# The epsilon of three layer norms as a constant third group of batch-norm statistics, in a decoder layer on eight cores

**Trace summary.** The page is one execution under the profiler, slowest core; times in us unless marked ns, Lnnn a source line. Parts: engine busy times, 40 slices in busy tenths (PEclk is TensorE's granted clock), DMA queues, the critical chain, the costliest instruction groups (busy, mean ns, idle before and its releaser), DMA issues.

```text
span 115.0 us, 3378 instructions; the slowest of 8 cores (114.4 to 115.0 us)
## 1 busy us (share of the span) xinstructions
PE 102.6 (89%) x1419; PEld 82.7 (72%) x1419; DVE 90.8 (79%) x182; ACT 69.3 (60%) x127; POOL 37.8 (33%) x64
## 2 busy tenths in 40 slices
PE   6979999999999979999979989999998998999900
PEld 2259997789777869666669855569665997999800
DVE  4497899988968884899979999987385389659781
ACT  4005976996725786837185896875995636546300
POOL 6170646093740099640060000000071035226231
PEclk9999999999999999999999999999999999999998
DMA  2999950000000000891035000000000000000022
GB/s 76 234 226 325 314 188 14 6 0 3 6 0 11 0 6 6 254 250 48 3 61 221 0 3 0 9 0 1 8 0 0 6 0 0 6 0 0 15 79 91
DMA packets 3647, 7.10 MB, mean 62 GB/s; under 512 B 496, under 2 KB 1584, under 8 KB 3632
## 3 DMA queue, kind: packets, MB, share of 16 engines
q1 hardware_dynamic: 3200, 4.53, 13.4%
q0 software_dynamic: 432, 2.36, 7.1%
HBM read 6.29 MB, written 0.52 MB: 59 GB/s over the span
## 4 chain that ended last, share of the span: by engine, by line
PE 55%; DVE 26%; ACT 8%; DMA 4%; issue 3%; POOL 2%; POOLq 1%; SPq 0%; ACTq 0%
PE psum L504 18%; DVE neg_max L950 10%; PE psum L678 9%; PE psum L742 5%; PE psum L601 4%; ACT probs L835 4%; PE psum L756 4%; DMA probs<-halves_dram 4%; PE psum L658 4%; PE psum L513 4%; DVE bn L1010 2%; DVE r L1023 2%; PE psum L622 2%; PE psum L638 2%; PE psum L661 2%
## 5 line engine op out<-in xcount | busy, mean ns | idle before, releaser
L950 DVE TENSOR_REDUCE neg_max<-psum 128x6 f32<-128x768 f32 (+1 forms) x32 | 33.5, 1085 | 1.5 <-PE psum L638 0.8
L835 ACT ACTIVATE probs<-psum 128x768 f32<-128x768 f32 (+1 forms) x32 | 28.2, 918 | 8.4 <-PE psum L661 7.1
L1100 POOL TENSOR_TENSOR rstd_x<-spread_x,half 128x1 f32<-128x1 f32 x8 | 4.9, 613 | 33.3 <-DVE spread_x L1012 33.3
L1111 POOL TENSOR_SCALAR_AFFINE_SELECT probs<-probs 128x512 f32<-128x512 f32 x16 | 10.1, 641 | 8.0 <-ACT probs L835 7.9
L504 PE MATMUL psum<-w_whole,o_turned 64*128 64x256 f32 x64 | 10.0, 396 | 0.1
L678 PE MATMUL psum<-probs,values_cv 128*32 128x256 f32 x128 | 8.4, 384 | 0.1
L846 ACT ACTIVATE x_in<-psum 128x256 f32<-128x256 f32 x12 | 4.5, 384 | 6.3 <-PE psum L742 3.1
L1104 POOL TENSOR_TENSOR stack_ck<-hidden,stack_q 128x256 fp32r<-128x256 f32 x6 | 4.4, 739 | 10.8 <-ACT stack_q L850 10.8
L992 DVE TENSOR_TENSOR hidden<-x_in,psum 128x256 f32<-128x256 f32 x12 | 4.9, 416 | 3.5 <-ACT x_in L846 3.5
L601 PE MATMUL psum<-projected_hi,select 64*128 64x256 f32 x64 | 7.4, 306 | 0.3 <-DVE projected_lo L937 0.2
L622 PE MATMUL psum<-stack_ck,stack_q 64*128 64x256 f32 x64 | 6.9, 305 | 0.6 <-DVE neg_max L950 0.3
(11 more groups left out here) (136 smaller groups left out, 286.5 us busy)
## 6 DMA issues: line engine op xcount, KB each, us to landing
gate_up<-gate_up_dram POOLq DMA_DIRECT2D x2, 768.0 KB, 7.3
down_w<-down_dram POOLq DMA_DIRECT2D x1, 768.0 KB, 5.6
o_un<-x_turned_dram SPq DMA_DIRECT2D x2, 256.0 KB, 4.5
probs<-halves_dram SPq DMA_DIRECT2D x2, 256.0 KB, 4.6
r<-ctx_turned_dram SPq DMA_DIRECT2D x2, 256.0 KB, 8.9
x<-blocks_dram SPq DMA_DIRECT2D x2, 256.0 KB, 9.9
x_in<-x_dram SPq DMA_DIRECT2D x1, 512.0 KB, 10.9
w_whole<-blocks_dram SPq DMA_DIRECT2D x2, 256.0 KB, 11.0
```

Of the source, the lines that this page charges most:

```text
L835: nc.scalar.activation(probs[:, slot:slot + 2, 0:width], two_banks(step)[:, :, 0:width], ACT.Exp, scale=CROSS_SCALE if what[0] == "c" else ...
L950: nc.vector.tensor_reduce(of_both, two_banks(step)[:, :, 0:(512 if what[0] == "c" else 3 * P)] .rearrange("p i (t k) -> p i t k", t=blocks ...
L1111: nc.gpsimd.affine_select(out=on_diagonal, in_=on_diagonal, compare_op=ALU.is_ge, fill=0.0, base=0, pattern=[[0, 4], [1, P]], channel_mult ...
```

**Old kernel.**

| what | before |
|---|---|
| time, median of 3 (lowest, highest) | 117.02 us (116.89, 118.57) |
| profiled execution, its own time | 116.81 us |
| span of its slowest core (of 8: 114.4 to 115.0) | 115.0 us |
| TensorE busy | 102.6 us (89%) |
| VectorE busy | 90.8 us (79%) |
| ScalarE busy | 69.3 us (60%) |
| GpSimd busy | 37.8 us (33%) |
| chain that ended last | PE 55%, DVE 26%, ACT 8%, DMA 4%, issue 3%, POOL 2% |

**Task.**

```python
def _layernorm(x, axis=-1, eps=1e-05):
    m = jnp.mean(x, axis=axis, keepdims=True)
    v = jnp.var(x, axis=axis, keepdims=True)
    return (x - m) / jnp.sqrt(v + eps)
...
x = _layernorm(x + _L0_attn_ref(x, w_qkv, w_o), axis=-1)                       # causal self attention
x = _layernorm(x + _L0_xattn_ref(x, ctx, ctx, Wq, bq, Wk, bk, Wv, bv, Wo, bo)) # cross attention
x = _layernorm(x + _L0_ffn_ref(x, w_gate, w_up, w_down), axis=-1)              # silu(gate) * up, down
```

**Change tried.** The tile `bn` gets nine numbers for each row of statistics in place of six. The last three are written once, at the start, with count 0, mean 0 and count times variance D * EPS. The aggregation reads all nine, so that its variance is the sum of the three products divided by the total count D, which is the variance plus EPS. The addition of its own is left out with the tile that it wrote, and so is the wait ahead of it; GpSimd reads the variance out of the aggregated pair.

```diff
-        bn = sb("bn", [P, QT, 6])
+
+        bn = sb("bn", [P, QT, 9])
         norms = {name: sb("norm_" + name, [P, TT, 2]) for name in ("x1", "x2", "y")}
-        spread = {name: sb("spread_" + name, [P, TT]) for name in ("x1", "x2", "y")}
...
                     for t in (ident_between, causal, ident, one_row):
                         nc.vector.memset(t[:], 0.0)
+                    nc.vector.memset(bn[:, :, 6:8], 0.0)
+                    nc.vector.memset(bn[:, :, 8:9], D * EPS)
                     nc.vector.memset(half[:], -0.5).then_inc(sem["constants_dve"], 1)
...
-                    own(nc.vector.bn_stats(bn[:, n, :], rows[:, t, :]))
-                    own(nc.vector.bn_aggr(norms[which][:, t, :], bn[:, n, :]))
-                    nc.vector.tensor_scalar(spread[which][:, t:t + 1], norms[which][:, t, 1:2], EPS, None, ALU.add).then_inc(sem["spread"], 1)
+                    own(nc.vector.bn_stats(bn[:, n, 0:6], rows[:, t, :]))
+                    nc.vector.bn_aggr(norms[which][:, t, :], bn[:, n, :]).then_inc(sem["spread"], 1)
...
-                    nc.gpsimd.tensor_tensor(rstds[which][:, t:t + 1], spread[which][:, t:t + 1], half[:], ALU.pow).then_inc(sem["rstd"], 1)
+                    nc.gpsimd.tensor_tensor(rstds[which][:, t:t + 1], norms[which][:, t, 1:2], half[:], ALU.pow).then_inc(sem["rstd"], 1)
```

**Effect.** Faster: a run takes 1.4% less time than it did.

The changed kernel took 115.5 us (median of 6 runs, 115.18 to 115.77). Its ratio to the kernel before is 0.9856, with a 95% interval of 0.9823 to 0.9889: some 1.7 us less, between 1.3 and 2.1. The six runs of the kernel before beside it had a median of 117.91 us, three of them at 118.5 us or more; in a later series of 19 runs it had 117.06 us (116.70 to 117.53).

A forecast was written before the change was run, and what follows sets the result against it. A chain through VectorE and GpSimd holds TensorE up where the change acts; elsewhere TensorE is the limit. Four norms give 1.6 us, less 0.1 and 0.3 us, leaving 1.2 us: 117.02 - 1.2 = 115.8 us, range 115.2 to 116.7.

The forecast's parts named there:

- the right four norms: s0, s1, c1 and the last norm lie on the path: 4 x 0.40 = 1.6 us gained at most.
- The sum of one norm: In each norm on the path, the second tile's power starts about 0.40 us earlier, from 0.18 us and 0.22 us.
- The first term: Second tile's statistics start 0.11 us behind the first aggregation's start in place of 0.29 us: 0.18 us gained.
- The second term: The second tile's own addition goes too, counted from its aggregation's start to the addition's: 0.22 us more.
- What is given back: Gains that a wait on ScalarE or a tile order takes back, above all in c1: 0.3 us off.
- The aggregation of nine: Aggregating nine numbers in place of six costs twelve times some 0.01 us: 0.1 us off.
- The way to the other side: A third group of zero count takes each aggregation from 0.18 to about 0.8 us: 120.4 us; slower by over 2%, chance 0.03.
- both terms: The two deductions from 1.6 us: 0.1 us for aggregating nine numbers, 0.3 us for gains another wait or order takes back.

**Why the prediction was right.**

The prediction was 115.8 us, between 115.2 and 116.7; measured were 115.5 us. It named the right four norms. Its sum of what they gain was too small, as it lacked a clash between two engines.

**What binds.** It said that TensorE waits for normalised tiles in s0, s1 and c1, that the end waits for the last norm, and that the norms of c0 and of the first feed-forward stage lie off the path. That held. With the addition put back in the four norms alone the kernel took 117.06 us, as before; with it put back in the other two alone it took 115.27 us, as with the whole change. This is the main cause of the measured outcome: of the 2.0 us of VectorE's busy time that went (90.8 to 88.8 us), only what four norms wait for counts. In the last of them the second tile's power ends 0.50 us sooner behind the start of the residual addition, and the stretch is 0.49 us shorter.

**The sum of one norm.** It said that the second tile's power starts 0.40 us sooner: 0.18 us because that tile's statistics no longer queue behind a wait and an addition, and 0.22 us for the second addition itself. The start moved by 0.38 us. The first term held (1.48 to 1.30 us). The statistics also took 0.38 us in place of 0.42 us, another 0.03 us. The second term was 0.17 us. The 0.22 us run from the aggregation's start to the addition's, but the power waits for the end of what it reads, and in the last norm of both kernels starts 0.08 us behind that end. Before, that was the addition's end, 0.37 us behind the aggregation's start; now it is the aggregation's own end, 0.20 us behind it. The first power ends 0.02 us behind the start of the second and does not delay it, as the prediction had it.

What the prediction missed is the length of the second power, 0.67 us before and 0.55 us after. With both normalisations held behind both powers, in the kernel before, the power took 0.55 us with its addition still in place. So 0.12 us was a clash with VectorE's normalisation of the first tile, which had started 0.15 us ahead of it. With the change the power starts 0.05 us ahead of that normalisation, and the clash is gone. The four norms, each on the slowest core of its trace, in us behind the start of the residual addition:

| norm | second power starts, before and changed | it takes, before and changed | it ends sooner by |
|---|---|---|---|
| s0 | 2.38, 1.99 | 0.67, 0.55 | 0.50 |
| s1 | 2.37, 2.00 | 0.69, 0.54 | 0.51 |
| c1 | 2.58, 2.20 | 0.67, 0.55 | 0.50 |
| last | 2.38, 2.00 | 0.67, 0.55 | 0.50 |

**What is given back.** It took off 0.3 us for gains that another wait or order takes back, above all in c1. This was in part misplaced, and some 0.1 us too small. The four ends of the table come to 2.0 us; the stretches from one residual addition to the next shrank by 0.41, 0.30, 0.37 and 0.49 us, 1.57 us in sum. So some 0.4 us was given back: 0.1 us in s0, 0.2 us in s1, 0.14 us in c1, and next to nothing at the end. The largest share lay in s1, and no norm went without one but the last. In s1 the second normalised tile was ready 0.50 us sooner, but TensorE's transpose started only 0.39 us sooner, as it came to wait for ScalarE. TensorE's two transposes of s1 in the changed kernel:

```profile
59.69 0.34 PE L513 MATMUL psum<-ident,x 64*128 64x64 f32 x4
60.33 0.34 PE L513 MATMUL psum<-ident,x 64*128 64x64 f32 x4 [0.30 <-ACT probs L835]
```

The wait is not shortened to nothing, but changes its releaser: that is where a gain on a path of several engines goes. The other tenth went later in the stretch, as did the tenth of s0. In c1 the second normalisation, which has other work of VectorE ahead of it, ended 0.37 us sooner, and the stretch shrank by as much.

**The aggregation of nine.** It took off 0.1 us. An aggregation takes 0.196 us in place of 0.182 us, twelve times 0.014 us. With six numbers and no epsilon at all, every stretch stayed within 0.02 us: the term is next to nothing. The way to the other side, a third group that takes the aggregation to 0.8 us, fell with the same 0.196 us; no row had given that price.

**Parts that do not add.** A wait behind each aggregation, with no addition, cost 0.27 us of the 1.57 us by the stretches (115.84 us against 115.5 us by the times); an unused addition with no wait cost 0.06 us. The rest, 1.24 us, was made by neither. It came of an addition that depends on the aggregation and that the power depends on: this puts the addition's end in place of the aggregation's ahead of each power, and it brought the clash. In the last norm, of the 0.50 us, the wait alone cost 0.16 us and the unused addition alone 0.06 us, against 0.17 us for the second addition and 0.12 us for the clash. In s0, s1 and c1 the wait alone made the second power end 0.14 to 0.16 us later too, but the stretches grew by only 0.07, 0 and 0.04 us: the last of a gain is the part that other waits and orders absorb. The traces show the later starts and the clash in all four norms of the path; a kernel that keeps the dependence and lacks only the clash, with nothing else moved, was not tried.

**The sum.** 1.2 us was forecast; it was 1.57 us by the stretches and 1.7 us (1.3 to 2.1) by the ratio. Four clashes of 0.12 to 0.14 us, 0.5 us, were missing. Against them stand 0.1 us, by which the four starts moved less than said, and some 0.05 us more given back than the 0.4 us taken off for both terms. Had the kernel before had no clash, the gain would have been some 1.1 us, an estimate from these numbers: most of the error lay in a term that was left out, and the number fell into the range all the same. The start of the kernel, which moves by some tenths from run to run, lies within the difference between the stretches and the ratio.

**What to carry to other kernels.**

In this kernel a removed instruction was worth its latency in the places where another engine waited for its result, and nothing elsewhere, whatever it did to the busy share: count those places first, from the waits of the engine that binds. Count the latency to the end of what the next engine reads, and not from start to start: taking out the second addition gave 0.17 us, as the power then waited for the aggregation's end, and not the 0.22 us between the two starts. An independent operation of the same size put off the next start by 0.03 us. Where a chain crosses to another engine, look at the durations on both sides: here the power's start went from 0.15 us behind a normalisation's to 0.05 us ahead of it, and the power became 0.12 us shorter. Once the first wait is shortened, look at what releases it next.

**What the runs showed of the hardware.**

GpSimd's power of one column took 0.55 us, but longer beside two instructions of VectorE that had started ahead of it. Over all cores of the kernels above, it took 0.66 to 0.69 us in the 80 places where VectorE's normalisation of one tile had started 0.13 to 0.16 us ahead, and ended 0.40 to 0.41 us behind that normalisation's end in each. It took 0.54 to 0.56 us in the 200 places where the normalisation had started at most 0.04 us ahead, or behind it. A pair in the first feed-forward stage shows the other instruction. In the kernel before, the power started 0.04 us ahead of VectorE's subtraction of two tiles:

```profile
105.67 0.56 POOL L1100 TENSOR_TENSOR rstd_y<-spread_y,half 128x1 f32<-128x1 f32 x1
...
105.71 0.43 DVE L997 TENSOR_TENSOR stack_ck<-hidden,stack_q 128x256 fp32r<-128x256 f32 x1
```

In the changed kernel it started 0.04 us behind it, and took 0.80 us; VectorE's own length hardly moved:

```profile
104.91 0.42 DVE L999 TENSOR_TENSOR stack_ck<-hidden,stack_q 128x256 fp32r<-128x256 f32 x1
104.95 0.80 POOL L1101 TENSOR_TENSOR rstd_y<-norm_y,half 128x1 f32<-128x1 f32 x1
```

Nothing waited for that one. This power, too, ended 0.41 us behind the end of VectorE's instruction. The order of starts is not the whole rule: with the wait alone the second power of the last norm started 0.03 us behind a normalisation and still took 0.55 us, while 0.04 us behind the subtraction it took 0.80 us. Why the two differ is open. The Trainium skill, page "SBUF — State Buffer", section "Who interferes with whom", says that VectorE in a mode that uses two ports, or with two inputs in SBUF, and GpSimd share a pair of ports, and that "Issue order, not op shape, decides who blocks". The subtraction, which has two inputs in SBUF, agrees with it by 0.56 us where the power started first and 0.80 us where it started second; so does the normalisation at 0.15 us ahead, but not the one at 0.03 us ahead, if the starts in a trace stand for the order of issue. Whether the normalisation ran in a mode of two ports, no run here shows.

A wait of VectorE for its own aggregation was not free: the next statistics started at 0.23 us in place of 0.11 us behind its start, and the kernel took 115.84 us in place of 115.5 us. The Trainium skill, page "VectorE: DVE Perf Modes", section "The DRAIN you can't avoid", reports for a row of eight copies that "the semaphore costs nothing extra here". For this short instruction with an independent one behind it the measurement differs, and it decides. Without waits, instructions of VectorE overlapped: the memsets at the start of the changed kernel began 0.01 us apart, though each lasts 0.06 us:

```profile
2.41 0.06 DVE L870 MEMSET bn<- 128x4 f32 x1
2.42 0.06 DVE L871 MEMSET bn<- 128x2 f32 x1
2.43 0.06 DVE L872 MEMSET half<- 128x1 f32 x1
```
